# Row transposes of the next expert tile moved from the head of a tile to the place before its down products

**Profile.** The page is one execution under the profiler, slowest core; times in us unless marked ns, Lnnn a source line. Parts: engine busy times, 40 slices in busy tenths (PEclk is TensorE's granted clock), DMA queues, the critical chain, the costliest instruction groups (busy, mean ns, idle before and its releaser), DMA issues. The chain is left out here.

```text
span 1419.5 us, 41284 instructions
## 1 busy us (share of the span) xinstructions
PE 1317.1 (93%) x13806; PEld 1067.1 (75%) x13807; DVE 1106.8 (78%) x2847; ACT 974.3 (69%) x2042; POOL 848.5 (60%) x1254
## 2 busy tenths in 40 slices
PE   2899999999999999999999999997698999999984
PEld 1577777777777777777777777775688999999973
DVE  5878788888888888888888888887577666666647
ACT  2477777787787877878778787776574555556540
POOL 3255677677676776767767677665374344344346
PEclk9999999999999999999999999999899999999995
DMA  5445445454454644444444444331922121121119
GB/s 139 119 108 142 124 130 141 125 148 132 129 144 124 152 109 118 121 112 126 109 116 119 117 121 111 102 88 39 147 56 55 51 54 51 50 55 52 52 42 340
DMA packets 168969, 155.14 MB, mean 109 GB/s; under 512 B 20387, under 2 KB 146217, under 8 KB 168788
## 3 DMA queue, kind: packets, MB, share of 16 engines
q1 hardware_dynamic: 148168, 124.53, 34.0%
q0 software_dynamic: 8640, 16.93, 3.9%
q10 hardware_dynamic: 11984, 11.42, 2.9%
HBM read 87.64 MB, written 66.07 MB: 108 GB/s over the span
## 5 line engine op out<-in xcount | busy, mean ns | idle before, releaser
L1186 ACT ACTIVATE probs<-p_exp 128x512 f32<-128x512 f32 x768 | 448.0, 603 | 134.4 <-PE p_exp L1006 117.5
L1640 POOL TENSOR_SCALAR_AFFINE_SELECT probs<-probs 128x256 f32<-128x256 f32 (+1 forms) x768 | 366.8, 486 | 278.1 <-ACT probs L1186 264.8
L1395 DVE TENSOR_REDUCE mx<-p_max 128x2 f32<-128x512 f32 x512 | 351.0, 687 | 135.9 <-PE p_max L980 134.8
L807 POOL DMA_INDIRECT pair_out<-probs,v x142 | 142.3, 1002 | 204.4 <-ACT probs L632 176.4
L1029 PE MATMUL p_out<-probs,v 128*32 128x256 f32 (+1 forms) x4096 | 220.2, 332 | 11.0 <-POOL probs L1640 3.1
L978 PE MATMUL p_max<-kt,qt 96*128 96x256 bf16 x1024 | 197.7, 274 | 22.4 <-DVE probs L1373 11.3
L1006 PE MATMUL p_exp<-qt,kt 100*128 100x256 bf16 x1024 | 195.3, 272 | 0.0
L1029 PEld LDWEIGHTS p_out<-probs,v 128*32 128x32 f32 x4096 | 112.3, 109 | 81.6 <-POOL probs L1640 20.4
L1398 DVE TENSOR_REDUCE mx<-p_max 128x4 f32<-128x512 f32 x256 | 172.7, 675 | 0.6 <-PE p_max L989 0.5
L1650 POOL DMA_INDIRECT rows_sorted<-h,idx x128 | 134.9, 1054 | 35.8 <-issue 19.3
L621 ACT ACTIVATE ot<-p_exp 128x512 f32<-128x512 f32 x142 | 84.9, 598 | 93.1 <-PE p_exp L535 88.9
(11 more groups left out here) (190 smaller groups left out, 2783.8 us busy)
## 6 DMA issues: line engine op xcount, KB each, us to landing
qt<-q_parts SPq DMA_DIRECT2D x64, 384.0 KB
q_parts<-part_h SPq DMA_DIRECT2D x96, 128.0 KB, 2.0
kt<-k_parts SPq DMA_DIRECT2D x128, 96.0 KB
v<-rows_sorted SPq DMA_DIRECT2D x71, 130.0 KB, 2.2
q_parts<-part_m SPq DMA_DIRECT2D x64, 128.0 KB, 2.0
kt<-k_parts SPq DMA_DIRECT2D x128, 64.0 KB
kt<-pair_out SPq DMA_DIRECT2D x16, 512.0 KB, 8.5
mods<-mod_rows SPq DMA_DIRECT2D x32, 192.0 KB
```

Source lines behind the costliest of these rows:

```text
L807: nc.gpsimd.indirect_dma_start(pair_out, bass.IndirectOffsetOnAxis(rows_in[j.slot][:, t, DIM:DIM + 1].bitcast(U32), 0), rows_out[:, j.slot ...
L1186: nc.scalar.activation(probs[:, g % 2, k, :], p_exp[:, k, :], ACT.Exp, scale=SCALE).then_inc(exp_done.sem, 1)
L1395: m = V.reduce_max(mx[:, w, 1, :, h8:h8 + 1].rearrange("p t o -> p (t o)"), p_max[:, bank, :].rearrange("p (t k) -> p t k", t=2), AX.X, ne ...
L1640: G.affine_select(out=blocks, in_=blocks, compare_op=ALU.is_ge, fill=zero, base=0, pattern=[[0, 2 if k < 2 else 4], [1, P]], channel_multi ...
```

**Old kernel.**

- time, median of 3: 1423.19 us
- the profiled execution: 1421.28 us, span 1419.5 us
- window 1080 to 1360 us, all in the looped tiles: TensorE busy: 280.00 us of 280.00
- same window: VectorE, ScalarE, GpSimd busy: 194.01, 165.26, 113.72 us
- same window: granted clock of TensorE: 1.00
- same window: row copies L749 (one for each tile): 58
- one tile: first matmul behind the down products, and the same one a tile later: 1182.53, 1187.38 us
- the second matmul there: 1182.73, 1187.58 us
- first matmul of the down products in these tiles: 1180.83, 1185.67, 1190.53 us
- matmuls further on in a group of passes start at: 1184.73, 1184.85, 1184.97 us
- first hidden product L760, start and length: 1185.93, 0.69 us
- second hidden product L760, start and length: 1184.29, 0.69 us

**Reference program.**

```python
logits = jnp.einsum('bth,eh->bte', x, router_w) + router_b
topv, topi = jax.lax.top_k(logits, TOP_K)
gates = jax.nn.softmax(topv, axis=-1)
def body(acc, inputs):
    e, gw, uw, dw = inputs
    w = jnp.sum(gates * (topi == e), axis=-1)
    h = jax.nn.silu(jnp.einsum('bth,fh->btf', x, gw)) * jnp.einsum('bth,fh->btf', x, uw)
    y = jnp.einsum('btf,hf->bth', h, dw)
    return (acc + y * w[..., None], None)
```

**Modification.** On TensorE the transposes of tile j+1 go from the head of part 0 to the place between part 0's products and the down products of part 1; on VectorE the row split goes from the head of part 0 to the place behind the first hidden product and the low weights. Only the very first tiles (`j.static and j.c < 1`) keep them in part 0, at its end.

```diff
         def tile_pe(pe, j, part):
             j1, jd = j.plus(1), j.plus(-1)
-            if part == 0 and t_active(j1):
-
-                pe.wait_ge(rows_loaded[j1.slot], 16 * (j1.turn + 1))
-                t_wait(pe, row_t_ready, j)
-                if j1.static and j1.c == 0:
-                    wait(pe, exp_done, LAST)
-                for t in range(2):
-                    m = nc.tensor.transpose(p_row_t[:, t * P:(t + 1) * P], rows_in[j1.slot][:, t, 0:DIM], idf[:])
-                m.then_inc(row_t_ps, 1)
             if part in (0, 2) and t_active(j):
...
                 three_passes(p_up[:, half, :], j.c % 2, 1, 2 * half).then_inc(up_ps, 1)
+            if part == (0 if j.static and j.c < 1 else 1) and t_active(j1):
+
+                pe.wait_ge(rows_loaded[j1.slot], 16 * (j1.turn + 1))
+                t_wait(pe, row_t_ready, j)
+                if j1.static and j1.c == 0:
+                    wait(pe, exp_done, LAST)
+                for t in range(2):
+                    m = nc.tensor.transpose(p_row_t[:, t * P:(t + 1) * P], rows_in[j1.slot][:, t, 0:DIM], idf[:])
+                m.then_inc(row_t_ps, 1)
             if part == 1 and t_active(jd):
...
         def tile_dve(dve, j, part):
...
                 bring_low(dve, j1)
-            if part == 0 and t_active(j1):
-                t_wait(dve, row_t_ps, j1)
-                t_wait(dve, up_ps, jd, 2, 2)
-
-                V.tensor_copy(rows_hi[:, j1.c % 2, :], p_row_t).then_inc(row_hi_ready, 1)
-                t_wait(dve, row_hi_ready, j1)
-                V.tensor_tensor(rows_lo[:, j1.c % 2, :], p_row_t, rows_hi[:, j1.c % 2, :].bitcast(F32), ALU.subtract).then_inc(row_t_ready, 1)
             if part in (0, 2) and t_active(j):
...
                 if half == 0 and t_active(j1):
                     bring_low(dve, j1)
+
+            if part == (0 if j.static and j.c < 1 else 1) and t_active(j1):
+                t_wait(dve, row_t_ps, j1)
+                t_wait(dve, up_ps, jd, 2, 2)
+
+                V.tensor_copy(rows_hi[:, j1.c % 2, :], p_row_t).then_inc(row_hi_ready, 1)
+                t_wait(dve, row_hi_ready, j1)
+                V.tensor_tensor(rows_lo[:, j1.c % 2, :], p_row_t, rows_hi[:, j1.c % 2, :].bitcast(F32), ALU.subtract).then_inc(row_t_ready, 1)
```

**Estimate beforehand.** The prediction took TensorE to bound the kernel before, at 4.85 us a tile, and a closed chain of 4.98 us to bound it after. 0.12 us more in about 60 tiles gave 7 us: likeliest 1430.5 us, range 1424 to 1437.

**Effect.** The edit cost 0.61% of the run time.

The changed kernel took 1432.34 us (median of 4, 1430.76 to 1432.74), the kernel before 1423.81 us in the same comparison. The ratio is 1.0061 with a 95% interval of 1.0049 to 1.0073, so the change costs 8.5 us (7.0 to 10.4 by the interval). The two profiled executions are further apart than the medians: their spans, from the first instruction to the last, are 1419.5 and 1430.9 us.

What follows compares the result with a forecast made beforehand.

Steps and rivals of the forecast that it cites:

- TensorE bounds the expert tiles before, with slack elsewhere.: Looped expert tiles: TensorE busy 280.00 of 280.00 us, 4.85 us a tile; ScalarE and VectorE have slack in fixed order.
- The chain sets the new period, 4.98 us by its terms.: One expert tile, gate to next gate: 1.00, 0.70, 1.18, 1.23, 0.45 and 0.42 us, sum 4.98, above TensorE's 4.85.
- an overlap of 0.1 on VectorE: In the chain: overlapping of neighbouring VectorE instructions may take off 0.1 us.
- a handover of 0.1: At the chain's end: the handover from VectorE to TensorE adds about 0.1 us, an estimate.
- 0.12 us more in each of about 60 tiles, 7 us.: Expert tiles: a period of 4.98 against 4.85 us, or 0.12 us more for each of about 60 tiles, 7 us.
- Nothing was counted for the 8 tiles inside the attention.: The 8 tiles hidden in the attention's last iterations have gaps around them; no added time was counted for them.
- A TensorE floor of 4.76 us: TensorE, transposes directly before the down products: one of two f32/fp32r turns goes, about 0.09 us less a tile.
- the forecast's other side (1418 us): Earlier SiLU handover and VectorE overlap put the loop under 4.76 us: 60 times 0.09 us off; faster by over 0.2%: 0.14.

**Why the prediction was right.**

The main cause of the measured 8.5 us (ratio 1.0061, 1.0049 to 1.0073): moving the row split on VectorE behind the weight subtraction closes a chain through every expert tile: gate product, SiLU, weight cast, weight subtraction, row split, next gate product. It takes 5.04 us in a looped tile where TensorE needs 4.84. Shortening the chain alone (half the weight subtraction left out, every order kept) brought the mean looped tile back from 5.080 to 4.843 us and the kernel to 1420.11 us, beside 1422.48 for the kernel before. Lengthening it by one VectorE copy that takes 0.27 us from start to start lengthened the tile by 0.27 us (1448.42 us), while the same copy did nothing in the kernel before (ratio 1.0004, 0.9992 to 1.0016).

- *TensorE bounds the expert tiles before, with slack elsewhere.* Right: a VectorE copy of 0.27 us added to every tile of the kernel before left its mean looped tile at 4.842 us.
- *The chain sets the new period, 4.98 us by its terms.* Right in mechanism. It measured 5.04 us: 1.00 from gate to SiLU, 0.71 to the cast, 1.18 to the weight subtraction, 1.14 to the row copy, 0.45 to the row subtraction, 0.42 for that, and 0.14 for the handover to TensorE. The forecast let an overlap of 0.1 on VectorE and a handover of 0.1 cancel; they measured 0.09 and 0.14.
- *0.12 us more in each of about 60 tiles, 7 us.* The tile was mis-sized, both ways. A looped tile lost 0.24 us on the mean: 0.20 in a plain one (5.04 against 4.84, where the forecast had 4.98 against 4.85), and another 0.03 since every sixth one takes 5.24 us. Before, the weight subtraction came 0.2 us late in every sixth tile too (5.03 us, and the next 4.66), but TensorE did not: its transposes followed each other every 4.84 or 4.85 us throughout. The delay fell into slack, and a closed chain has none. The tiles behind the loop lost only 0.04 us (4.88 against 4.85 us), as the same chain is 4.87 us there: 0.94 from gate to SiLU, 0.63 to the cast, 0.53 from the row subtraction to the gate. So the traces have 11.2 us in 47 looped tiles, the medians 8.5 us in all. That the forecast 7 us and the measured 8.5 are near each other is partly luck, as errors cancel.
- *Nothing was counted for the 8 tiles inside the attention.* The profiled pair agrees: ahead of the 47 looped tiles the changed kernel is not late (1090.15 us against 1090.33 at the same weight subtraction). What stays open is that the medians are 3 us closer together than this pair. The granted clock may be part of it: in 13 later executions of the kernel before on one chip it was 0.976 to 0.979 in the six that took less than 1421 us and 0.975 or 0.976 in the seven others, and in the four of the changed kernel it was 0.978 or 0.979. That is not shown to be the cause, and no run isolates it.
- *A TensorE floor of 4.76 us, 0.09 under the 4.85 before, from one less turn between f32 work (transposes, down products) and fp32r work (gate, up).* Wrong, and it was the basis of the forecast's other side (1418 us). No 0.09 us goes away with the turn: with the chain shortened and the transposes in their new place, the first gate product held the engine 0.11 us instead of 0.21, but the transposes 0.22 instead of 0.13, and gate to gate stayed 4.84 us. The step is one of the recorded matmul starts alone. In the kernel before, the gate product's row starts 0.02 us behind its weight load's (1184.17 and 1184.15), where its neighbour's stands 0.12 behind (1184.38 and 1184.26). By the starts of the weight loads the two transposes take 0.21 us in either place and the first gate product 0.11. A gap read from matmul starts was put down to the wrong neighbour. The Trainium skill, "TensorE: Matmul & The Clock Gate", section "LDWEIGHTS (loading the stationary operand)", gives columns / 1.2 ns for a weight load, an estimate of about 107 ns for 128 columns. The trace is near that: from the first weight load of the 16 down products to the load behind them it is 1.78 us, 0.111 each, and two transposes take 0.21 us.

The move of the transposes on TensorE is thus neutral, and the move of the split on VectorE carries all the loss. With the split moved and the transposes left in place the kernel took 1444.34 us (ratio 1.0164, 1.0142 to 1.0186), as the transposes then wait for the split too and stand inside the chain, 5.17 us a plain tile. With the transposes moved, the split between the hidden product and the weight subtraction, and the register read of the expert's offset ahead of all three, it took 1421.88 us (ratio 0.9994, 0.9984 to 1.0003).

**What to carry to other kernels.**

VectorE had about 30% idle time, and the place of its work set the period all the same. So list what stands between one tile's first product and the next tile's on every engine, in program order, add the starts' distances from a trace, and compare that sum with the busy engine's time for a tile. Work moved from a place with slack into such a chain costs time as far as the sum exceeds the busy engine's time: here a chain of 5.04 us over 4.84 cost 0.2 us a tile, though the split alone is 0.87 us. Work added to a chain that is already over costs its full distance from start to start (0.27 us for a copy). A change that moves work on two engines should be priced as two changes; here the one on TensorE was free. A busy share of matmuls says little on gaps of some tenths of a microsecond; here the weight loads' share showed them.

**What the runs showed of the hardware.**

- A register read from memory ahead of the weight subtraction cost nothing while VectorE waited for the cast anyway. Directly behind an instruction of the row split it left 0.41 us of idle time, put down to "issue"; read early, that went, and the kernel went from 1439.51 to 1421.88 us (ratios 1.0123 and 0.9994).
- Of two VectorE instructions of which the second does not use what the first wrote, the second started about 0.09 us before the first one's end (a 1.23 us subtraction, the next start 1.14 us on; a 0.35 us copy, the next 0.27 us on). The row subtraction, which uses the copy, starts 0.03 us behind its end. The dose of an added instruction is the distance of the starts.
- In the looped code every sixth tile, as often as the loop's body repeats, is 0.2 us longer in the chain (5.24 against 5.04 us), and the chain is 0.17 us shorter in the tiles behind the loop (4.87 us). I read both as the cost of the loop's turn and of waits that compare with a register, which is not shown: no run changed the loop.
